# Two engines jump into their main program ahead of their first waits; early numbering and list move in front of TensorE's own groups

## The chip, the cores and the metric

The kernel runs on the 8 cores of one Trainium2 chip. Each core computes 512 of 4096 output rows with its own engines: TensorE (PE; PEld is its weight load), VectorE (DVE), ScalarE (ACT), GpSimd (POOL), and SyncE (SP), which only issues transfers here. No core talks to another. The metric is device time in microseconds of the slowest core.

## What is computed

```python
def _L0_gnn_ref(x, adj, W, b):
    a = (adj == 1).astype(x.dtype)
    deg = jnp.sum(a, axis=1, keepdims=True)
    agg = jnp.einsum('ij,jf->if', a, x) / deg
    return agg @ W.T + b

def _L1_gnn_ref(h, adj, W, a):
    Wh = h @ W
    a1, a2 = (a[:F_OUT, 0], a[F_OUT:, 0])
    e = leaky_relu((Wh @ a1)[:, None] + (Wh @ a2)[None, :], negative_slope=0.2)
    e = jnp.where(adj > 0, e, NEG_INF)
    return jax.nn.elu(jax.nn.softmax(e, axis=1) @ Wh)

x = layernorm(x + _L0_gnn_ref(x, adj, L0_gnn_W, L0_gnn_b))
x = layernorm(x + _L1_gnn_ref(x, adj, L1_gnn_W, L1_gnn_a))
```

`x` is 4096 x 128 float32, `adj` 4096 x 4096 int32 with about one entry in a thousand set, symmetric, with a full diagonal. The second layer needs the first layer's rows only for nodes that a core's own 512 nodes reach.

## The kernel before

**Own part.** Each core has the nodes in an order that puts its own 512 first. SyncE issues, in this order, the small `w0t`, the four tiles `xt` of the transposed features (512 KB each), and the eight own tiles `own_t` of the adjacency columns (1 MB each) into five slots. The sixth to eighth own tile wait until VectorE and ScalarE have read the slot that they use (lines 357 to 361). VectorE derives a power-of-two scale from all `xt` tiles (`scale_part`). TensorE projects the features in eight groups (`project_group`, L624). ScalarE writes the high half of each projected group (`high_part`, L491), VectorE the low half (`low_part`, L871); TensorE needs both to reuse its PSUM banks and for its own groups (`own_group`, L635, 16 matmuls each), which sum over an own tile after VectorE has turned it into 0 and 1 (`own_binary`, L878).

**Which nodes are reached.** In the same loop ScalarE (`find_reached`, L502) and VectorE (L885) find for each node whether an own node reaches it. From these flags VectorE and TensorE make a list of reached nodes: VectorE sums flags (`flag_nodes`), TensorE numbers them with three small matmuls (`number_slots`, L644 to L646), VectorE places them (`place_nodes`, L908 to L932), TensorE lists them (`list_nodes`, L654), and VectorE writes the index (`index_nodes`, L942). This is done twice: early, for the first two tiles (EARLY_GROUPS = 2), and late, for all seven. The early list lets GpSimd start the first two gathers; these also wait until the seventh own tile has landed.

**Rounds.** A gather brings the records of 128 reached nodes, 4736 words each (2.42 MB), in two indirect DMAs (L415, L417). Five records fit. A round turns a record with TensorE (L715), aggregates it (L729), and carries through the second layer. There are twelve rounds here. The end is the softmax's division, ELU and the last layer norm.

**Order and waits.** Each engine runs its instructions strictly in the order written; a wait stops all that stand behind it. DMAs run on queues of their own once issued. The program text of each engine is laid out in blocks: a short opening, then blocks for a rare case ("wide") and for more than twelve rounds ("many"), then the usual block. `rounds` ends an engine's opening with a branch to the usual block (`eng.br(f"usual_{name}")`, L314), where `before()` comes first: `own_part` on ScalarE and `first_gathers` on GpSimd. On ScalarE the opening holds the wait for `w0t`, an `Abs` of it (L481), the wait for the first `xt` tile and the transfer `w1_all` (L483), the wait for the last `xt` tile and the transfers `b0` and `x_own` (L485, L486). On GpSimd it holds the constants and the addition of `x_own` and `b_rows` (L402).

## Time and profile before

| | |
|---|---|
| time, three runs | 159.59, 159.98 (median), 160.83 us |
| the profiled execution's own time | 159.49 us |
| its span, slowest core (6) | 157.7 us |
| spans of the eight cores | 153.7 to 157.7 us |
| busy: PE, DVE, ACT, POOL | 74%, 76%, 42%, 37% |
| data moved by DMA | 38.54 MB, mean 244 GB/s |

A span runs from the first to the last instruction of one core; the measured time has 1.8 us more around it. Busy shares are means over stages with different limits and say little alone. In the rows, a bracket at the end is idle time of the engine just before the instruction, and what ended it; "issue" means that nothing the profile shows was waited for.

### The profile page before, as it was taken

The page shows a single profiled execution, that of the slowest core. Times are in us where ns is not written, and L with a number is a line of the kernel's source. Part 1 is how long each engine was busy: PE and PEld are TensorE (multiplying, and loading weights), DVE is VectorE, ACT ScalarE, POOL GpSimd, SP SyncE. Part 2 cuts the span into 40 slices and gives each one's busy share as a digit, 9 for nine tenths or more (in the row PEclk, how much of TensorE's full clock was granted, in tenths as well). Part 3 has the DMA queues.
Part 4 walks back from the last instruction along what each step waited for, and adds up shares of the span by engine and source line. Part 5 has one row for each costly group of instructions (what it writes and reads, how often), then busy time and mean ns, then how long its engine had stood idle before and what let it go on. Part 6 is the DMA issues. An engine that isn't in the chain of part 4 may idle for free.

```text
span 157.7 us, 2742 instructions; the slowest of 8 cores (153.7 to 157.7 us)
## 1 busy us (share of the span) xinstructions
PE 117.0 (74%) x905; PEld 101.9 (65%) x905; DVE 119.2 (76%) x303; ACT 65.5 (42%) x187; POOL 58.4 (37%) x68
## 2 busy tenths in 40 slices
PE   0093439996898287859599599999989799995800
PEld 0092339985777266747479387988979699984700
DVE  5157256979999898979875688895978788927692
ACT  3000074999400031364533735754282525646411
POOL 4000000200480188898855075968325041211012
PEclk9998555599999559999959879999999999999965
DMA  3799999799179999999999999999999930000002
GB/s 44 256 318 303 321 363 326 212 314 301 48 226 289 297 313 323 323 334 315 319 309 356 330 328 316 354 338 312 347 319 349 347 148 0 4 0 0 0 0 69
DMA packets 5928, 38.54 MB, mean 244 GB/s; under 512 B 871, under 2 KB 1384, under 8 KB 2024
## 3 DMA queue, kind: packets, MB, share of 16 engines
q0 software_dynamic: 3456, 27.07, 52.2%
q1 hardware_dynamic: 2016, 10.68, 21.6%
q10 hardware_dynamic: 434, 0.53, 1.2%
q8 instruction: 9, 0.15, 0.4%
q14 instruction: 13, 0.11, 0.2%
HBM read 40.04 MB, written 0.26 MB: 256 GB/s over the span
## 4 chain that ended last, share of the span: by engine, by line
DMA 32%; PE 23%; DVE 17%; issue 14%; POOL 6%; ACT 4%; SPq 2%; ACTq 1%; POOLq 0%; DVEq 0%
DMA arena<-rec_rest,index 26%; PE ps L729 8%; DMA arena<-xt 6%; PE ps L624 5%; PE ps L747 3%; DVE weights L932 3%; DVE own L878 3%; PE ps L635 3%; POOL arena L415 2%; PE ps L715 2%; POOL arena L417 2%; DVE a L1018 2%; SPq L354 2%; DVE reach L885 1%; PE ps L702 1%
## 5 line engine op out<-in xcount | busy, mean ns | idle before, releaser
L729 PE MATMUL ps<-xparts,a01t 128*128 128x257 f16 x384 | 51.3, 284 | 2.3 <-ACT a01t L539 2.3
L729 PEld LDWEIGHTS ps<-xparts,a01t 128*128 128x128 fp8e5 x384 | 38.9, 102 | 9.0 <-issue 2.7
L427 POOL TENSOR_TENSOR rstd<-vare,minus_half 128x1 f32<-128x1 f32 x16 | 17.6, 1105 | 37.5 <-DVE vare L1000 37.5
L539 ACT ACTIVATE a01t<-ps 128x512 f32<-128x512 f32 x24 | 13.9, 597 | 32.1 <-PE ps L715 31.9
L624 PE MATMUL ps<-w0t_sb,arena 128*128 128x128 f32 x64 | 14.0, 408 | 12.5 <-DMA arena<-xt 7.6
L715 PE MATMUL ps<-ident,a 128*128 128x128 f32 x96 | 15.2, 291 | 10.1 <-DVE a L1018 6.8
L624 PEld LDWEIGHTS ps<-w0t_sb,arena 128*128 128x128 f32 x64 | 13.2, 314 | 12.9 <-issue 12.9
L715 PEld LDWEIGHTS ps<-ident,a 128*128 128x128 f32 x96 | 11.2, 147 | 12.5 <-DVE a L1018 8.6
L635 PE MATMUL ps<-xparts,own 128*128 128x257 f16 x128 | 15.6, 280 | 1.6 <-DVE own L878 1.6
L635 PEld LDWEIGHTS ps<-xparts,own 128*128 128x128 fp8e5 x128 | 12.5, 100 | 4.0 <-DVE own L878 2.0
L502 ACT ACTIVATE a<-arena 128x512 int8<-128x512 int32 x21 | 13.0, 622 | 2.6 <-issue 2.5
L1018 DVE TENSOR_SCALAR a<-arena 128x2048 fp8e5<-128x2048 int32 x6 | 7.4, 1227 | 7.1 <-DMA arena<-rec_rest,index 7.1
L1053 DVE SCALAR_TENSOR_TENSOR weights<-weights,e2s,mask 128x512 f32<-128x512 f32 (+1 forms) x12 | 9.2, 783 | 4.2 <-ACT weights L548 4.2
L548 ACT ACTIVATE weights<-e_rows,e2s 128x512 f32<-128x512 f32 (+1 forms) x16 | 12.3, 801 | 0.2
L747 PE MATMUL ps<-whs,weights 128*128 128x129 f32 x96 | 12.1, 276 | 0.2 <-DVE weights L1065 0.2
L415 POOL DMA_INDIRECT arena<-rec_first,index x6 | 8.9, 1481 | 7.9 <-DVE mask L969 6.9
L491 ACT ACTIVATE xparts<-ps,xw_scale 128x512 f16<-128x512 f32 x8 | 5.1, 684 | 15.7 <-issue 15.7
L747 PEld LDWEIGHTS ps<-whs,weights 128*128 128x128 f32 x96 | 11.3, 192 | 0.4 <-DVE weights L1065 0.4
L402 POOL TENSOR_TENSOR x_own_sb<-x_own_sb,b_rows 128x512 f32<-128x512 f32 x1 | 1.3, 1267 | 25.1 <-DVE b_rows L865 25.1
L520 ACT ACTIVATE x1t<-ps 128x128 f32<-128x128 f32 x16 | 4.5, 279 | 14.5 <-PE ps L696 14.4
L524 ACT ACTIVATE e2s<-ps,rstd 128x2 f32<-128x2 f32 x16 | 4.2, 263 | 13.9 <-PE ps L702 13.9
L878 DVE TENSOR_SCALAR own<-arena 128x2048 int8<-128x2048 int32 x8 | 9.7, 1218 | 0.0
(135 smaller groups left out, 206.3 us busy)
## 6 DMA issues: line engine op xcount, KB each, us to landing
arena<-own_t SPq DMA_DIRECT2D x8, 1024.0 KB, 13.7
arena<-xt SPq DMA_DIRECT2D x4, 512.0 KB, 8.1
x_own_sb<-x_own ACTq DMA_DIRECT2D x1, 256.0 KB, 9.2
w_all_sb<-w_all ACTq DMA_DIRECT2D x1, 129.0 KB, 9.1
out<-arena SPq DMA_DIRECT2D x1, 128.0 KB, 1.7
out<-arena ACTq DMA_DIRECT2D x1, 128.0 KB, 2.0
arena<-rec_first,index POOLq DMA_INDIRECT x6, 24.0
arena<-rec_rest,index POOLq DMA_INDIRECT x6, 25.7
```

The lines of the kernel that those rows point to most:

```text
L415: pool.indirect_dma_start(rec_in(k)[:, 0:REC_FIRST], None, rec_first[:, :], where, **bound).then_inc(rec_landed[s], 16)
L427: nc.gpsimd.tensor_tensor(rstd[:, c % OT:c % OT + 1], vare[:, c % OT:c % OT + 1], minus_half[:, 0:1], ALU.pow).then_inc(rstd_ready, 1)
L502: nc.scalar.activation(junk[:, b], own_in[:, i % IN_SLOTS, b], ACT.Relu, accum_out=reach[:, (q - 1) * NB + b:(q - 1) * NB + b + 1]).then_i ...
L539: nc.scalar.activation(a01t[:, k % 2, half * N // 8:(half + 1) * N // 8].bitcast(F32), ps[:, 2 + half, :], ACT.Copy).then_inc(copied, 1)
L548: nc.scalar.activation(weight[:, c % 2, cols], e1_rows[:, cols], ACT.Relu, bias=e2a_minus[:, c:c + 1], scale=e2[:, c:c + 1]).then_inc(weig ...
L624: mm = nc.tensor.matmul(ps[:, XW_BANK + q % XW_BANKS, b * F:(b + 1) * F], xt_sb[:, (q * NB + b) * P:(q * NB + b + 1) * P], w0t_sb[:], star ...
L635: mm = nc.tensor.matmul(ps[:, OWN_BANKS[c], 0:XW], own01[:, q * NB + b, c * P:(c + 1) * P].bitcast(F8), xparts[:, q * NB + b, :], start=(i ...
L715: mm = nc.tensor.transpose(ps[:, 2 + half, j * P:(j + 1) * P], words[:, j * P:(j + 1) * P], ident[:])
L729: mm = nc.tensor.matmul(ps[:, 4 + k % 2, 0:XW], a01t_tiles[:, k % 2, q, :, b], xparts[:, q * NB + b, :], start=(q == 0 and b == 0), stop=( ...
L747: mm = nc.tensor.matmul(att_ps(t), prob_of(c)[:, t * P:(t + 1) * P], whs[:, c, :], start=(c == first and t % ATT == 0), stop=(c == last), ...
L878: nc.vector.tensor_scalar(own01[:, q * NB:(q + 1) * NB, :].rearrange("p b i -> p (b i)"), own_in[:, i % IN_SLOTS].rearrange("p b i -> p (b ...
L1018: nc.vector.tensor_scalar(a01[:, k % 2, HALF:N].bitcast(F8), adj[:, HALF:N], 1.0, -1.0, ALU.is_equal, ALU.mult, saturate=False).then_inc(b ...
```

## The change

Three moves, and one added instruction.

- ScalarE: all of its opening goes from before the branch into the first lines of `own_part`, behind the branch. In front of the branch stand now a wait for two memsets of GpSimd and an `Abs` of one column into a new scratch tile `warm`.
- GpSimd: the addition of `x_own` and `b_rows` and three waits go from before the branch to the start of `first_gathers`.
- TensorE: the early numbering comes ahead of own group 1 instead of behind it, the early list ahead of own group 2 instead of behind it. The late numbering stays ahead of own group 6.

```diff
@@ gpsimd @@
-            pool.wait_ge(small_landed, 16)
-            pool.wait_ge(b_rows_ready, 1)
-            nc.gpsimd.tensor_tensor(xb_own[:], x_own_sb[:], b_rows[:]...).then_inc(xb_own_ready, 1)
-
...
-            pool.wait_ge(norm_consts, 2)
...
             def first_gathers():
+                pool.wait_ge(norm_consts, 2)
+                pool.wait_ge(small_landed, 16)
+                pool.wait_ge(b_rows_ready, 1)
+                nc.gpsimd.tensor_tensor(xb_own[:], x_own_sb[:], b_rows[:]...).then_inc(xb_own_ready, 1)
                 pool.wait_ge(early_counted, 1)
@@ scalar @@
-            act.wait_ge(w_landed, 16)
-            nc.scalar.activation(w0_abs, w0t_sb[:], ACT.Abs).then_inc(x_top_ready, 1)
-            act.wait_ge(xt_landed[0], 16)
-            act.dma_start(w1_all_sb[:, 0:2 * F + 2], w1_all).then_inc(w1_landed, 16)
-            act.wait_ge(xt_landed[NQ // 2 - 1], 16)
-            act.dma_start(b0_sb[:], b0).then_inc(b_landed, 16)
-            act.dma_start(x_own_sb[:], x_own).then_inc(small_landed, 16)
+
+            act.wait_ge(norm_consts, 2)
+            nc.scalar.activation(warm[:], minus_half[:, 0:1], ACT.Abs)
...
             def own_part():
+                act.wait_ge(w_landed, 16)
+                nc.scalar.activation(w0_abs, w0t_sb[:], ACT.Abs).then_inc(x_top_ready, 1)
+                act.wait_ge(xt_landed[0], 16)
+                act.dma_start(w1_all_sb[:, 0:2 * F + 2], w1_all).then_inc(w1_landed, 16)
+                act.wait_ge(xt_landed[NQ // 2 - 1], 16)
+                act.dma_start(b0_sb[:], b0).then_inc(b_landed, 16)
+                act.dma_start(x_own_sb[:], x_own).then_inc(small_landed, 16)
                 act.wait_ge(ones_ready, 1)
@@ tensor @@
                 for i in range(NQ - 1):
-                    if i == NQ - 2:
-                        number_slots(1, NK)
-                    own_group(i)
                     if i == EARLY_GROUPS - 1:
                         number_slots(0, EARLY_GROUPS * NB)
                     elif i == EARLY_GROUPS:
                         list_nodes(0, EARLY_GROUPS * NB, EARLY)
+                    elif i == NQ - 2:
+                        number_slots(1, NK)
+                    own_group(i)
                 own_group(NQ - 1)
```

ScalarE before, from the start of its program (the last row is the branch to the usual block):

```order
L478 UNCONDITIONAL_BRANCH
L481 ACT_TABLE_LOAD
L481 ACTIVATE early_rec<-w0t_sb 128x128
L483 DMA w_all_sb<-w_all 128x258
L485 DMA b_sb<-b 1x128
L486 DMA x_own_sb<-x_own 128x512
L314 UNCONDITIONAL_BRANCH
```

ScalarE now, from the start, and then from the start of its usual block (L324 is the end of the block ahead of it; nearly 490 rows lie between the two pieces):

```order
L477 UNCONDITIONAL_BRANCH
L481 ACT_TABLE_LOAD
L481 ACTIVATE warm<-minus_half 128x1
L315 UNCONDITIONAL_BRANCH
...
L324 UNCONDITIONAL_BRANCH
L502 ACTIVATE early_rec<-w0t_sb 128x128
L504 DMA w_all_sb<-w_all 128x258
L506 DMA b_sb<-b 1x128
L507 DMA x_own_sb<-x_own 128x512
L486 ACTIVATE xparts<-ps,xw_scale 128x4x128 x4
```

The `Abs` of `w0t` and the three transfers stand behind the branch instead of ahead of it. The one table load stays at the start.

TensorE before, from its last projection groups to the late numbering (`own` is the own tile as 0 and 1, L635 an own group of 16 matmuls):

```order
L624 MATMUL ps<-w0t_sb,arena 128x128 x8
L635 MATMUL ps<-xparts,own 128x257 x32
L644 MATMUL ps<-flag,before 128x8
L645 MATMUL ps<-flag_before,ones 128x8
L646 MATMUL ps<-flag_cum,ones 128x1
L635 MATMUL ps<-xparts,own 128x257 x16
L654 MATMUL ps<-weights 128x2 x8
L635 MATMUL ps<-xparts,own 128x257 x48
```

TensorE now, the same stretch:

```order
L626 MATMUL ps<-w0t_sb,arena 128x128 x8
L637 MATMUL ps<-xparts,own 128x257 x16
L646 MATMUL ps<-flag,before 128x8
L647 MATMUL ps<-flag_before,ones 128x8
L648 MATMUL ps<-flag_cum,ones 128x1
L637 MATMUL ps<-xparts,own 128x257 x16
L656 MATMUL ps<-weights 128x2 x8
L637 MATMUL ps<-xparts,own 128x257 x64
```

One own group instead of two stands ahead of the early numbering, two instead of three ahead of the early list, and four behind the list instead of three before the late numbering.

## Rows read from the trace of the kernel before

**Rows 1.** Cores: span of each and mean granted TensorE clock.

```profile
core 3: 156.8 us, clock 0.891
core 5: 153.7 us, clock 0.901
core 6: 157.7 us, clock 0.881
```

**Rows 2.** The page, core 6 in 40 slices of 3.94 us: granted TensorE clock (tenths), DMA traffic.

```profile
PEclk9998555599999559999959879999999999999965
GB/s 44 256 318 303 321 363 326 212 314 301 48 226 289 297 313 323 323 334 315 319 309 356 330 328 316 354 338 312 347 319 349 347 148 0 4 0 0 0 0 69
```

**Rows 3.** Windows of three cores; last three columns: granted clock, DMA share, GB/s.

```profile
core 3: us, PE busy (x) PEld busy (x) DVE busy (x) ACT busy (x) POOL busy (x), PEclk, DMA share, GB/s
...
40.00:46.00 6.00, 5.67 (x52) 4.71 (x53) 5.93 (x17) 0.07 (x1) 5.11 (x4) 1.00 0.58 163
...
core 5: us, PE busy (x) PEld busy (x) DVE busy (x) ACT busy (x) POOL busy (x), PEclk, DMA share, GB/s
...
40.00:46.00 6.00, 5.68 (x53) 4.71 (x52) 5.93 (x20) 0.00 (x0) 4.25 (x4) 1.00 0.82 296
...
core 6: us, PE busy (x) PEld busy (x) DVE busy (x) ACT busy (x) POOL busy (x), PEclk, DMA share, GB/s
0.00:40.00 40.00, 23.64 (x142) 21.39 (x143) 25.02 (x58) 18.43 (x49) 2.90 (x14) 0.79 0.89 276
40.00:46.00 6.00, 5.15 (x48) 4.03 (x46) 5.97 (x10) 1.06 (x4) 4.23 (x3) 1.00 0.25 68
...
60.00:120.00 60.00, 51.15 (x414) 44.42 (x412) 48.68 (x120) 28.56 (x85) 37.84 (x38) 0.94 1.00 329
```

**Rows 4.** Chain of waits of core 6 in order of time: start, duration, what.

```profile
14.02 6.40 issue
...
95.04 28.28 DMA arena<-rec_rest,index
```

**Rows 5.** Timeline of core 6: start, duration, engine, line, operation, idle before and releaser.

```profile
2.22 0.09 POOL L398 MEMSET eps_col<- 128x4 f32 x1
...
9.51 4.78 DVE L839 TENSOR_REDUCE x_top<-arena 128x1 f32<-128x1024 f32 x4 [4.97 <-issue]
...
16.59 0.15 DVE L857 TENSOR_SCALAR xw_scale<-xw_inv 128x1 f32<-128x1 f32 x1
20.51 2.43 ACT L491 ACTIVATE xparts<-ps,xw_scale 128x512 f16<-128x512 f32 x4 [15.70 <-issue]
...
26.01 0.63 ACT L502 ACTIVATE a<-arena 128x512 int8<-128x512 int32 x1 [2.47 <-issue]
...
27.95 0.75 DVE L871 SCALAR_TENSOR_TENSOR xparts<-ps,xw_scale,xparts 128x512 f16<-128x512 f32 x1 [0.71 <-ACT xparts L491]
...
30.42 4.30 PE L635 MATMUL ps<-xparts,own 128*128 128x257 f16 x32
...
34.81 0.17 DVE L908 TENSOR_TENSOR slot<-ps,far 128x8 int32<-128x8 f32 x1 [0.82 <-PE ps L646]
...
39.15 0.15 DVE L942 TENSOR_SCALAR early_index<-ps 128x2 uint32<-128x2 f32 x1
...
41.16 1.72 POOL L415 DMA_INDIRECT early_rec<-rec_first,early_index  x1 [12.50 <-issue]
...
54.51 1.97 POOL L415 DMA_INDIRECT arena<-rec_first,index  x1 [6.88 <-DVE mask L969]
```

**Rows 6.** DMA, core 6: 40 to 46 us in 40 slices; queue q14 from 14 to 20.5 us.

```profile
GB/s 0 55 0 0 0 0 0 0 0 0 0 0 0 0 0 0 0 0 0 0 0 0 0 0 0 0 0 0 0 143 215 502 72 143 72 72 430 358 287 358
...
q14 instruction: 1, 0.01, 0.3%
```

**Rows 7.** Own tiles' transfers (L361), core 6: issues, and microseconds from issue to landing.

```profile
L361 SPq DMA_DIRECT2D arena<-own_t x8: 328/449/739, 4.5 to 33.4; - x8
...
DMA to landing us min/median/max: 6.9/13.7/22.9
```

More of the change, by code:

```diff
@@ L172, in build @@
         mark = sb("mark", [P, 1], F32)
+        warm = sb("warm", [P, 1], F32)
         reach = sb("reach", [P, NK], F32)
@@ L398, in _ @@
             nc.gpsimd.memset(eps_col[:], EPS).then_inc(norm_consts, 1)
-            pool.wait_ge(small_landed, 16)
-            pool.wait_ge(b_rows_ready, 1)
-            nc.gpsimd.tensor_tensor(xb_own[:], x_own_sb[:], b_rows[:].rearrange("p (t f) -> p t f", t=1).to_broadcast(
-                [P, OT, F]), ALU.add).then_inc(xb_own_ready, 1)
             def gather(k, index=index):
@@ L431, in first_gathers @@
             def first_gathers():
+                pool.wait_ge(norm_consts, 2)
+                pool.wait_ge(small_landed, 16)
+                pool.wait_ge(b_rows_ready, 1)
+                nc.gpsimd.tensor_tensor(xb_own[:], x_own_sb[:], b_rows[:].rearrange("p (t f) -> p t f", t=1).to_broadcast(
+                    [P, OT, F]), ALU.add).then_inc(xb_own_ready, 1)
                 pool.wait_ge(early_counted, 1)
```

## The prediction

> **What bounds the kernel now.** I read the cores first [rows 1]: spans run from 153.7 (core 5) to 157.7 us (core 6, the slowest), with core 3 at 156.8. Next the 40 slices of core 6 [rows 2], 3.94 us each: from the second slice to the 32nd the DMA engines move 212 to 363 GB/s, with one hole, 48 GB/s in the eleventh from 39.4 to 43.4 us. The windows by core [rows 3] say what this hole is worth. From 60 to 120 us core 6 moves 329 GB/s at a DMA share of 1.00: there the records' gathers are the limit. Up to 40 us it moves 276 GB/s, and I take the same for cores 3 and 5, which have the same tiles to load; from 40 to 46 us core 6 moves 68, core 3 163 and core 5 296. The difference of 6 x (296 - 68) = 1.37 MB between cores 5 and 6 takes 4.2 us at 329 GB/s, and their spans differ by 4.0. The chain of waits of core 6 [rows 4] agrees: it runs over a transfer from 95.04 to 123.3 us, behind which some 34 us of computing follow. So the end moves with the start of the gather stream, and the question is what sets that start.
>
> The timeline [rows 5] follows it back. GpSimd issues the first gather at 41.16, about 1.9 us behind the early index (39.15 plus 0.15), and the finer DMA view [rows 6] shows no traffic until its 30th slice of 0.15 us, at 44.35: 3.2 us from issue to packets. The index comes out of a dense VectorE sequence, which started late because ScalarE did. VectorE has the scale at 16.74 (16.59 plus 0.15), but ScalarE makes its first high part at 20.51. It had nothing to wait for by then; it had jumped just before 14.02, where 6.40 us of "issue" begin [rows 4]. In just that stretch one packet of the instruction queue q14 moved [rows 6]. I read this as ScalarE standing without its program until the packet came through a loaded DMA. VectorE shows the same behind its own jump: 4.97 us of "issue" ahead of its row at 9.51. The Trainium skill, "Runtime: NRT & Kernel Launch", section "Instruction fetch mechanics", says that a taken branch out of the window held makes the engine wait for a DMA fetch; by that rule, the trace agrees, with its 6.40 us.
>
> **Part 1, ScalarE's jump.** It moves from 14.0 to about 2.4 us: behind GpSimd's last memset, at 2.22 [rows 5], and an `Abs` of one column that keeps the table load ahead of the branch. The fetch now lasts at least 2.0 us and at most 6.40 us (the two stops seen are 4.97 and 6.40; nothing excludes the full one, and the lighter load at 2.4 us may shorten it). I take 5, by the nearer row at 9.51: ScalarE goes on at 7.4, at worst 8.8. What is behind it now: `w0_abs`, wanted by TensorE only after VectorE's four reductions, which end at 14.29 (9.51 plus 4.78); the `w1_all` transfer, which waits for the first `xt` tile as before and is wanted after the second set of projections; `b0` and `x_own`, which wait for the last `xt` tile as before. All of it is hidden. Gain on the path: 20.51 against 16.74 plus 0.1, so **3.7 us**.
>
> A second stop follows: ScalarE waits 2.47 us of "issue" ahead of its row at 26.01 [rows 5], in the middle of a loop without waits. VectorE's low part at 27.95 then waits 0.71 us for ScalarE. With the jump early the second page has some 10 us to come, so the stop goes: **0.7 us**, at least 0. The same section of the skill calls crossing a block boundary mostly hidden; by it this 0.7 would stay, the index would come at 34.8 instead of 34.1, and the forecast would hold all the same, as the next part of the sum shows. The row names no other releaser, so I take the row.
>
> **Part 2, numbering ahead of own group 1.** On TensorE the early numbering stands behind 32 own matmuls (30.42, 4.30 us), and VectorE waits 0.82 us for it at 34.81. It now stands behind 16 of them, 2.15 us earlier, so the wait goes: **0.8 us** here. On cores whose TensorE ran those matmuls at full clock there is no such wait, so the part is worth 0 to 0.8. The list's move ahead of own group 2 brings VectorE nothing, since the index is read only at 39.15, behind other work; TensorE instead waits for VectorE's placing, 1 to 2 us, and the own groups behind it slip by that. Their cover: the late numbering, which I find 0.6 us later against the shifted schedule, still under VectorE's last own tile.
>
> **Part 3, GpSimd's jump.** Its addition waited for `b_rows`, which TensorE and VectorE make before the low part at 27.95, and the jump came right behind; the first gather followed 12 us later, at 41.16, and its bracket of 12.50 us covers any stop of 4.97 or 6.40. Worth 0. With the index 5 us earlier that cover would shrink to about 7 us, hardly more than the longest stop seen; the early jump takes this away.
>
> **The sum.** Early index: 3.7 + 0.7 + 0.8 = 5.2 us earlier, at 34.1. What is late next are the own tiles. First gathers also wait for the seventh. The last of eight is issued at 33.4 and, if it takes the shortest time shown, lands 6.9 us behind, 40.3 [rows 7]. Tiles 6 to 8 are issued when slots come free, which moves 3.7 to 5 us ahead and fills the dip of 212 GB/s in the eighth slice [rows 2] (118 GB/s below 330 over 3.94 us, 0.46 MB, 1.4 us). So the eighth lands at about 39, the seventh at about 36, the gather is issued at 36.5, and its packets come at 39.7: the stream starts 4.6 us earlier than at 44.35. With the hole filled, each core reaches 11.05 MB (40 x 276) at 39.3 and has 6.7 us left to 46 at 300 to 331 GB/s, 13.1 to 13.3 MB. Core 6 has 11.45 MB now, so it gains (13.1 - 11.45)/0.329 = 5.0 us, to 152.7. Core 3 has 40 x 0.276 + 6 x 0.163 = 12.02 MB and gains 3.3, to 153.5. Core 5 has 12.82 MB and gains 0.9, to 152.8. The slowest is then core 3 at 153.5. The profiled execution took 159.49 against its span of 157.7, 1.8 more, so 155.3. The median of the runs is 159.98, 0.5 above the profiled one; I leave that in the range. **Forecast 155.3 us**, chance 0.70. Its own range: 153.6 (core 3 gains 5.0 like core 6) to 157.2 (0.5 for the median, 0.7 and 0.8 left out, which come off the index but partly not off the stream).
>
> **Rivals.**
> *The tiles hold the gathers.* If the own tiles don't come faster, the seventh lands at 36.8 (the eighth's 40.3 less 1.05 MB at 300 GB/s) and the gathers' packets queue with the eighth until 40.3. Then the stream starts 2 us earlier on core 6, and 1 us on core 3, whose hole is smaller: slowest 155.8 (core 3; core 6 is at 155.7), time 157.6. For it: cores with an early start move no more than 289 to 296 GB/s there. Against: the dip of 212. Chance 0.12.
>
> *The change doesn't do what it says.* The stop would be the first work behind the jump, not the fetch, or the page fetched at 2.4 would not be kept over the waits. 159.5. Against: VectorE's stop ends in work of quite another kind. Chance 0.09.
>
> *TensorE stays at half clock, slower than before.* TensorE's clock is granted at 5 tenths, the level of 1.2 GHz, from 15.8 to 31.5 us [rows 2]; the new idle time ahead of the list might keep it there. Own groups 2 to 5 stand before the late numbering; 2.15 us each at present, they cost at most twice that, 8.6 us more. The third gather, now at 54.51, is due at 49.5 and its packets at 52.7; it has slack until the two early records (4.85 MB at 329 GB/s, 14.7 us) are through at 54.4: 1.7 us. Beyond it each microsecond is a hole: 8.6 - 1.7 = 6.9, time 162.2. It makes the kernel slower than before from 1.7 + 4.2 = 5.9 us on. Against: the work that TensorE has between the scale and the own groups comes 3.7 us earlier and is no shorter, so the clock should rise no later than now. Chance 0.05.
>
> *The early fetches delay VectorE's.* ScalarE's and GpSimd's requests at 2.4 stand ahead of VectorE's at 4.5 in the same queue. If served one after another at 4.9 us each, VectorE starts 9 us later than 9.51 and the scale with it; net of 3.7 that is 5.6 slower, 165.1; it decides above 3.7. Against: at 2.4 us only the small `w0t` and the first `xt` tiles are under way, and the first slice shows 44 GB/s [rows 2]. Chance 0.04.
>
> **How the numbers follow.** This kernel's runs tell 1% (158.4 to 161.6) from no change. Forecast and first rival are faster by more: 0.82. The second is within 1%: 0.09. The last two: 0.09. The range, 153.5 to 158.1, holds the forecast's own range and the first rival and leaves out 0.18 plus the edges.
>
> **What would show it.** ScalarE's first row of the own part below 9 us; its first high part within 0.3 of the scale, on every core; no "issue" of 2 us in its reach loop; the scale still at 16.7; the early index at 34 to 35; no slice under 200 GB/s between 4 and 120 us; 40 to 46 us at 300 GB/s on all cores. `b0` is a small doubt: it is issued at 13 us as now, while TensorE wants it 3.7 us earlier; a stop of TensorE there would lower the sum. The forecast is wrong if the hole persists, or if it is filled and the spans stay, since then computing and not the stream sets the end.

## The result, and the profile after

The changed kernel takes **158.01 us** (median of four runs, 156.67 to 158.48), the kernel before beside it 160.27 (159.59 to 160.83): ratio 0.9855, 95% interval 0.981 to 0.990. Timed a second time, on another occasion (experiment 13), the ratio was 0.9918, interval 0.988 to 0.996. So it is faster, by 0.8 to 1.5%, about the bound of 1% that the prediction set, where 2.9% were forecast. The profiled execution took 158.25 us. Cores, after:

```profile
core 3: 156.5 us, clock 0.872
core 4: 156.0 us, clock 0.873
core 5: 152.2 us, clock 0.910
core 6: 151.4 us, clock 0.915
```

Core 6, the slowest before [rows 1], is now the fastest; core 3 gained 0.3 us. The slices of core 3, the slowest now, 3.91 us each ([rows 2] shows core 6):

```profile
PEclk9997555996999559999959869999999999998675
GB/s 40 271 292 339 325 292 342 350 322 253 82 319 240 285 318 322 332 336 333 312 343 329 334 337 337 328 336 330 327 334 348 327 123 4 0 0 0 0 0 69
```

The hole in the eleventh slice is still there: 82 GB/s, where core 3 itself had 36 before. Core 3 had no dip in its eighth slice before either (295 GB/s); core 6, which had 212 there and 48 in the hole, has 377 and 185 now. The windows of core 3, columns as in [rows 3]:

```profile
40.00:46.00 6.00, 6.00 (x58) 5.24 (x57) 5.82 (x20) 0.00 (x0) 4.06 (x4) 1.00 0.68 223
60.00:120.00 60.00, 51.34 (x418) 44.95 (x417) 48.71 (x118) 29.16 (x89) 39.36 (x37) 0.94 1.00 333
```

From 40 to 46 us the core moves 223 GB/s (163 before), not the 300 that the forecast needed; the eight cores move 142 to 366. The timeline of core 3 says why; columns as in [rows 5]:

```profile
2.35 0.20 ACT L481 ACTIVATE warm<-minus_half 128x1 f32<-128x1 f32 x1 [0.26 <-POOL eps_col L399]
9.22 0.31 ACT L502 ACTIVATE early_rec<-w0t_sb 128x128 f32<-128x128 f32 x1 [6.68 <-issue]
9.25 5.49 ACTq L504 DMA_DIRECT2D w_all_sb<-w_all  x1
14.78 0.59 ACTq L506 DMA_DIRECT2D b_sb<-b  x1
17.07 0.15 DVE L859 TENSOR_SCALAR xw_scale<-xw_inv 128x1 f32<-128x1 f32 x1
17.31 2.43 ACT L486 ACTIVATE xparts<-ps,xw_scale 128x512 f16<-128x512 f32 x4 [7.77 <-DVE xw_scale L859]
19.02 3.75 PE L626 MATMUL ps<-w0t_sb,arena 128*128 128x128 f32 x16 [1.18 <-DVE xparts L873]
23.64 0.59 PE L670 MATMUL ps<-w_all_sb 128*128 128x2 f32 x2 [0.88 <-DMA w_all_sb<-w_all]
25.20 0.74 DVE L873 SCALAR_TENSOR_TENSOR xparts<-ps,xw_scale,xparts 128x512 f16<-128x512 f32 x1
28.14 1.27 POOL L429 TENSOR_TENSOR x_own_sb<-x_own_sb,b_rows 128x512 f32<-128x512 f32 x1 [25.83 <-DMA x_own_sb<-x_own]
28.25 1.19 DVE L894 TENSOR_SCALAR flag<-reach 128x8 f16<-128x8 f32 x1
30.00 1.95 PE L637 MATMUL ps<-xparts,own 128*128 128x257 f16 x16
32.14 0.15 DVE L910 TENSOR_TENSOR slot<-ps,far 128x8 int32<-128x8 f32 x1
33.98 0.84 PE L656 MATMUL ps<-weights 128*128 128x2 f16 x8 [2.03 <-DVE weights L934]
34.69 2.52 PE L637 MATMUL ps<-xparts,own 128*128 128x257 f16 x11
36.45 0.15 DVE L944 TENSOR_SCALAR early_index<-ps 128x2 uint32<-128x2 f32 x1
```

The row at 34.69 is cut off by the end of its view at 37 us: it has the first 11 of 64 matmuls.

ScalarE's first high part now starts 0.1 us behind the end of the scale (17.31 against 17.22), where it stood 3.8 us behind it on core 6 [rows 5]; that holds on all eight cores. But the `w1_all` transfer, which ScalarE issued in 0.38 us before, now takes 5.49 us to issue (5.0 to 6.1 on the eight cores), and the transfer only starts behind that. TensorE is through with its projections at 22.77 and waits for `w1_all` until 23.64; behind it stand `b_rows`, VectorE's next low part (25.20), and the index. The chain of waits of core 3 has the transfer in it:

```profile
9.25 14.35 DMA w_all_sb<-w_all
94.75 26.10 DMA arena<-rec_rest,index
```

On cores 1 and 5 this wait of TensorE is 2.6 to 3.0 us, for their projections end at 21.1; core 4 has none, and the mean of the eight is 1.4.

A second delay stands beside it. `x_own` is issued at 15.4, behind `w1_all` in ScalarE's queue, and lands so late that GpSimd's addition waits for it on all eight cores; in the kernel before it waited for `b_rows` on all eight. So the addition now runs while VectorE makes its flags for the early numbering. The row of VectorE at 28.25 takes 1.19 us, and the addition at 28.14 ends at 29.41, just before it (29.44). In the kernel before, and in experiments 3, 12, 14 and 15, where the addition is over by then, this row takes 0.15 to 0.16 us on every core. In the change, on each of the eight cores, one small row of VectorE in this chain takes 0.6 to 1.1 us longer than elsewhere, 0.9 on the mean, and ends 0.02 to 0.04 us behind the addition. It stands on the way to the index.

Over all eight cores the index comes at 35.9 us on the mean (38.0 before), the gathers' first packets at 41.3 (42.7), the last aggregate ends at 138.1 (140.1). These means are taken from the timelines of the eight cores, and the same three are given below for each kernel as *index*, *packets* and *aggregate*.

### The profile page after: what moved, and what is told of

Same layout as the page of the kernel before. It is cut to its first block, busy times and chain, and to the rows that moved or that the text cites. A ratio compares the mean times of both kernels' runs of the same rounds, so it can differ in the third digit from the quotient of the medians.

```text
span 156.5 us, 2743 instructions; the slowest of 8 cores (151.4 to 156.5 us)
## 1 busy us (share of the span) xinstructions
PE 119.2 (76%) x905; PEld 104.4 (67%) x905; DVE 120.3 (77%) x303; ACT 65.9 (42%) x188; POOL 60.1 (38%) x68
## 4 chain that ended last, share of the span: by engine, by line
DMA 37%; PE 24%; DVE 14%; issue 14%; POOL 6%; ACT 2%; POOLq 0%; DVEq 0%
DMA arena<-rec_rest,index 25%; DMA w_all_sb<-w_all 9%; PE ps L731 8%; PE ps L637 6%; PE ps L749 5%; POOL arena L411 3%; DVE weights L934 3%; DMA w0t_sb<-w0t 2%; PE ps L717 2%; DVE a L1020 2%; DVE xparts L873 1%; POOL arena L413 1%; POOL xb L454 1%; PE ps L704 1%; PE ps L656 1%
## 5 line engine op out<-in xcount | busy, mean ns | idle before, releaser
L731 PE MATMUL ps<-xparts,a01t 128*128 128x257 f16 x384 | 52.3, 288 | 2.3 <-ACT a01t L541 2.3
L731 PEld LDWEIGHTS ps<-xparts,a01t 128*128 128x128 fp8e5 x384 | 39.4, 103 | 9.5 <-issue 2.7
L421 POOL TENSOR_TENSOR rstd<-vare,minus_half 128x1 f32<-128x1 f32 x16 | 18.7, 1168 | 36.5 <-DVE vare L1002 36.5
L637 PE MATMUL ps<-xparts,own 128*128 128x257 f16 x128 | 16.4, 291 | 0.0
L637 PEld LDWEIGHTS ps<-xparts,own 128*128 128x128 fp8e5 x128 | 13.1, 104 | 2.5
L749 PE MATMUL ps<-whs,weights 128*128 128x129 f32 x96 | 13.5, 299 | 0.0
L749 PEld LDWEIGHTS ps<-whs,weights 128*128 128x128 f32 x96 | 12.9, 215 | 0.0
L411 POOL DMA_INDIRECT arena<-rec_first,index x6 | 9.4, 1568 | 7.8 <-DVE mask L971 7.1
L1055 DVE SCALAR_TENSOR_TENSOR weights<-weights,e2s,mask 128x512 f32<-128x512 f32 (+1 forms) x12 | 8.6, 727 | 4.4 <-ACT weights L550 4.3
L522 ACT ACTIVATE x1t<-ps 128x128 f32<-128x128 f32 x16 | 4.5, 280 | 14.4 <-PE ps L698 14.3
L1020 DVE TENSOR_SCALAR a<-early_rec 128x2048 fp8e5<-128x2048 int32 x6 | 7.6, 1266 | 1.8 <-DMA early_rec<-rec_rest,early_index 1.2
## 6 DMA issues: line engine op xcount, KB each, us to landing
x_own_sb<-x_own ACTq DMA_DIRECT2D x1, 256.0 KB, 12.6
```

Source lines behind the costliest of these rows:

```text
L411: pool.indirect_dma_start(rec_in(k)[:, 0:REC_FIRST], None, rec_first[:, :], where, **bound).then_inc(rec_landed[s], 16)
L421: nc.gpsimd.tensor_tensor(rstd[:, c % OT:c % OT + 1], vare[:, c % OT:c % OT + 1], minus_half[:, 0:1], ALU.pow).then_inc(rstd_ready, 1)
L637: mm = nc.tensor.matmul(ps[:, OWN_BANKS[c], 0:XW], own01[:, q * NB + b, c * P:(c + 1) * P].bitcast(F8), xparts[:, q * NB + b, :], start=(i ...
L731: mm = nc.tensor.matmul(ps[:, 4 + k % 2, 0:XW], a01t_tiles[:, k % 2, q, :, b], xparts[:, q * NB + b, :], start=(q == 0 and b == 0), stop=( ...
L749: mm = nc.tensor.matmul(att_ps(t), prob_of(c)[:, t * P:(t + 1) * P], whs[:, c, :], start=(c == first and t % ATT == 0), stop=(c == last), ...
L1020: nc.vector.tensor_scalar(a01[:, k % 2, HALF:N].bitcast(F8), adj[:, HALF:N], 1.0, -1.0, ALU.is_equal, ALU.mult, saturate=False).then_inc(b ...
```

## Experiments

The theory after the result: the early jump has only moved ScalarE's second stop, from the reach loop into `w1_all`'s issue, where TensorE pays for it. (The second delay above, by `x_own`, was not part of it.) Its rivals were that address borders in the program set the stop; that the stop is not what keeps the gain away; and that other parts of the change carry it.

### 1 and 2: other addresses

```diff
             def wide_pass(n):
+                for _ in range(12):
+                    nc.scalar.activation(warm[:], minus_half[:, 0:1], ACT.Copy)
                 nc.scalar.activation(f2a[:], f2[:], ACT.Copy, scale=ALPHA).then_inc(f2a_ready, 1)
```

> The changed kernel with 12 instructions more in ScalarE's block for the rare case, which never runs; they only shift the addresses of the usual block. Theory (page): the 5.0 to 6.1 us that the transfer w1_all now takes to issue are the wait for the second page of ScalarE's program, whose border falls just behind the first two instructions of the usual block. 12 instructions further on, the border is passed: w1_all issues in 0.4 us, b0 at about 13, w1_all lands before 18, TensorE waits for neither, the early index comes at 34 to 35 us on all cores instead of 34.8 to 37.0, time about 156.0 against the change's 158.0. Rival (queue): a transfer that ScalarE issues at 7 to 10 us waits 5 us for the descriptors of SyncE's tiles; then nothing moves: issue 5 to 6 us, 158.0.

> The same with 64 never-run instructions. Page theory: if a page holds 128 instructions (8192 bytes of the q14 packets over 64), the usual block starts in the middle of a page, some 60 instructions before the next border, which is then some way into the reach loop (the loop has about 7 instructions per tile); by then the next page has long come. As with 12: issue 0.4 us, 156.0. Queue rival: nothing moves, 158.0.

The diff is that of experiment 1; experiment 2 has 64 for 12. Measured: 0.9879 (0.979 to 0.997) and 0.9885 (0.984 to 0.993); `w1_all`'s issue takes 5.2 to 6.35 and 5.1 to 6.4 us. Moving ScalarE's block by 12 or 64 instructions changes nothing that can be measured. As experiment 11 will show, this did not test borders well, because the issue is held for a reason of its own.

### 3: the three transfers on SyncE

```diff
@@ sync @@
+            sp.dma_start(w1_all_sb[:, 0:2 * F + 2], w1_all).then_inc(w1_landed, 16)
+            sp.dma_start(b0_sb[:], b0).then_inc(b_landed, 16)
             for i, q in enumerate(OWN_ORDER):
+                if i == 2:
+                    sp.dma_start(x_own_sb[:], x_own).then_inc(small_landed, 16)
@@ scalar, own_part @@
-                act.wait_ge(xt_landed[0], 16)
-                act.dma_start(w1_all_sb[:, 0:2 * F + 2], w1_all).then_inc(w1_landed, 16)
-                act.wait_ge(xt_landed[NQ // 2 - 1], 16)
-                act.dma_start(b0_sb[:], b0).then_inc(b_landed, 16)
-                act.dma_start(x_own_sb[:], x_own).then_inc(small_landed, 16)
```

> The changed kernel, with w1_all and b0 issued by SyncE behind the xt tiles, and x_own behind the second own tile, instead of by ScalarE. Both theories: TensorE finds w1_all and b0 landed (before 16 us), and the early index is at 34 to 35 us on all cores, time about 156.0. They differ on ScalarE: by the page theory a stop of some microseconds can stand elsewhere in its first instructions, hidden before the scale; by the queue rival there is none. If the end is not moved by the index at all (a third view: TensorE's own pace sets the end), the time stays at 158.0.

Measured: 0.980 (0.971 to 0.989); index 33.0, packets 39.6, aggregate 136.3. Timeline of core 3:

```profile
17.32 3.75 PE L625 MATMUL ps<-w0t_sb,arena 128*128 128x128 f32 x16 [2.00 <-DVE xparts L872]
20.87 0.42 PE L669 MATMUL ps<-w_all_sb 128*128 128x2 f32 x2
35.52 2.60 POOL L415 DMA_INDIRECT early_rec<-rec_first,early_index  x1 [11.73 <-DMA arena<-own_t]
```

TensorE goes from its projections to `w_all` without a wait, and the index comes 2.9 us earlier than with the change, and 1 us earlier than either theory expected. The scale itself came 0.3 us earlier in this execution; counted from the scale the index gains 2.6 us. The edit removes both delays, that of `w1_all` and that of `x_own`: GpSimd's addition is released by `b_rows` again and starts at 22.2 to 23.4 us, ahead of VectorE's flags. From the rows of the change, some 1.4 us of the gain are TensorE's wait and some 0.7 to 0.9 the row held beside the addition; no run separates the two. SyncE also issues `w1_all` at 3.7 to 5.0 us, earlier than the kernel before did. The packets gain only 1.7 us of it: the first gather now waits for an own tile, as its bracket says.

### 4: TensorE's move alone

```diff
@@ the kernel before, tensor @@
-                    if i == NQ - 2:
-                        number_slots(1, NK)
-                    own_group(i)
                     if i == EARLY_GROUPS - 1:
                         number_slots(0, EARLY_GROUPS * NB)
                     elif i == EARLY_GROUPS:
                         list_nodes(0, EARLY_GROUPS * NB, EARLY)
+                    elif i == NQ - 2:
+                        number_slots(1, NK)
+                    own_group(i)
```

> The kernel before with TensorE's move alone (early numbering ahead of own group 1, early list ahead of own group 2). My sum: 0 to 0.8 us earlier index, on the cores whose early projections run at half clock (in the profile before, cores 0, 3 and 6: VectorE's wait of 0.8 us for the numbering goes), nothing on the others: 159.7 to 160.3. Rival: TensorE's idle time ahead of the list lowers its clock and delays the late numbering: 161 or more.

Measured: 1.0019 (0.997 to 1.006); index 37.6, packets 42.8. Nothing.

### 5: work ahead of the transfer

```diff
             def own_part():
+                for j in range(1, 25):
+                    nc.scalar.activation(warm[:, j:j + 1], minus_half[:, 0:1], ACT.Abs)
                 act.wait_ge(w_landed, 16)
```

> The changed kernel with 24 more one-column Abs at the start of ScalarE's usual block, ahead of the wait for w0t. It asks what ScalarE's second stop hangs on. Theory (second fetch): ScalarE goes on behind its jump with a first piece of program, and needs a second piece, a packet of q14, some 5 us after; the w1_all issue only happened to be the place. Then the stop of 4 to 6 us shows as issue ahead of one of the fillers or of the Abs of w0t, ScalarE goes on at 13 to 15 us, and the w1_all issue takes 0.4 to 0.7 us as before the change; w1_all lands as late as in the changed kernel. Rival (the transfer itself): issuing a DMA from a place behind the jump is slow, or the issue waits for loaded DMA queues; then the fillers run without a stop, 24 x about 0.2 us, and the w1_all issue still takes 5 us or more, ending at 14.5 to 19. Time 157 to 160 by either.

One run: 162.99 us, slower than either expected. ScalarE of core 3:

```profile
8.62 1.04 ACT L502 ACTIVATE warm<-minus_half 128x1 f32<-128x1 f32 x10 [6.07 <-issue]
14.43 0.58 ACT L502 ACTIVATE warm<-minus_half 128x1 f32<-128x1 f32 x5 [4.77 <-issue]
14.87 4.99 ACTq L506 DMA_DIRECT2D w_all_sb<-w_all  x1
```

Both were half right. A stop of 4.0 to 5.6 us does come among plain instructions, behind the tenth on all eight cores, so there is a second fetch that no transfer causes. And the transfer's issue still takes 4.7 to 5.8 us, a third stop.

### 6 and 7: ScalarE's jump alone, GpSimd's jump alone

Edits: the kernel before with the change's `@@ scalar @@` part alone, and with its `@@ gpsimd @@` part alone.

> The kernel before with ScalarE's move alone (opening behind the jump, one-column Abs ahead of it); GpSimd and TensorE as before. Theory: this part carries the whole gain of the change. First high part within 0.3 us of the scale on all cores, w1_all issue 5 to 6 us, early index at 35.5 to 36.5 on the mean of the cores (38.0 before, 35.9 with the whole change), time 0.982 to 0.990 of before, as the whole change. Rival: GpSimd's jump adds something once the index comes earlier, since its own stop of 5 to 6 us then reaches the path; then the first gathers here come later than with the whole change by 1 us or more and the ratio is 0.992 or above.

> The kernel before with GpSimd's move alone. Theory: worth nothing, ratio 0.995 to 1.005, early index at 38, first packets of the gathers at 42.7 on the mean. Rival: the earlier fetch request stands ahead of VectorE's or ScalarE's in the queue of instructions and makes them later (scale later than 16.4 by over 0.5 us, ratio above 1.005), or it frees a fetch from the loaded stretch at 20 to 30 us and makes the rest earlier (ratio below 0.995).

Measured: 1.0006 (0.997 to 1.004) and 1.0021 (0.998 to 1.006). Experiment 6 is the surprise: index 36.3, nearly as early as with the whole change (35.9), but packets 42.5. Its rival held. GpSimd, core 1:

```profile
28.81 1.28 POOL L403 TENSOR_TENSOR x_own_sb<-x_own_sb,b_rows 128x512 f32<-128x512 f32 x1 [26.50 <-DMA x_own_sb<-x_own]
40.13 2.45 POOL L416 DMA_INDIRECT early_rec<-rec_first,early_index  x1 [10.03 <-issue]
```

The transfer of `x_own`, queued behind the slow issue of `w1_all`, lands late, so GpSimd adds at 28.81 (26.36 on this core before) and only then jumps. Two packets of q14 follow, ending at 34.5 and 38.4, the second 8.3 us behind the end of the addition; the index is there at 37.10, the gather starts at 40.13. On the mean it starts 3.0 us behind the index (2.0 before, 2.2 with the whole change).

### 8: only `w1_all` on SyncE

```diff
@@ sync @@
+            sp.dma_start(w1_all_sb[:, 0:2 * F + 2], w1_all).then_inc(w1_landed, 16)
@@ scalar, own_part @@
-                act.wait_ge(xt_landed[0], 16)
-                act.dma_start(w1_all_sb[:, 0:2 * F + 2], w1_all).then_inc(w1_landed, 16)
```

> The changed kernel with the w1_all transfer alone issued by SyncE, behind the last xt tile; b0 and x_own stay on ScalarE behind its jump. Theory (w1_all landing late held TensorE, and with it VectorE's low part and the index): w_a at 21 to 22 us, early index at 32.5 to 33.5 on the mean as where all three transfers were moved, time 0.975 to 0.985 of before; ScalarE's second stop is still there and shows ahead of or in the b0 issue, hidden unless it ends behind the scale (16.3). Rival 1: x_own or b0 in the queue of ScalarE matter, so the index stays at 34.5 or later. Rival 2: the stop moves to b0's issue and is counted from there (13.2 plus 5 us = 18), so ScalarE is 1.5 to 2 us late for its first high part, and the index comes at 34.5 to 35.5.

Measured: 0.981 (0.974 to 0.988); index 34.0, packets 40.4, aggregate 137.7. Nearly the gain of experiment 3. The time is within what was expected; the index is 0.5 us later than expected, between the theory and its rivals. The scale came 0.6 us later here than in experiment 3 (16.6 against 15.9), and counted from the scale the index is only 0.3 later. `x_own` lands earlier than in the change too: the addition starts at 23.5 to 26.0 us (26.5 to 28.8 there) and still meets VectorE's flags on cores 1, 2, 5 and 7. So this run does not measure `w1_all` by itself either. The first issue behind the jump is now that of `b0`. ScalarE of core 1:

```profile
12.57 2.82 ACTq L505 DMA_DIRECT2D b_sb<-b  x1
15.43 0.36 ACTq L506 DMA_DIRECT2D x_own_sb<-x_own  x1
```

and of core 0:

```profile
14.04 0.53 ACTq L505 DMA_DIRECT2D b_sb<-b  x1
```

On core 1 a packet of q14 ends at 14.4, after this issue has begun; on core 0 the last had ended at 12.6.

### 9 and 10: the change without TensorE's, without GpSimd's part

Edits: the changed kernel with the order of TensorE as before; with GpSimd's addition and waits back in front of its jump.

> The changed kernel without TensorE's move: ScalarE's and GpSimd's jumps early, early numbering and list behind their own groups as before. Alone, ScalarE's jump brought 0 (1.0006), GpSimd's 0 (1.0021), TensorE's 0 (1.0019), together they bring 1.2 to 1.5%. Theory: the gain is that of the pair of jumps. With ScalarE's alone the first gather stood 3.0 us behind the index on cores 1, 3, 5 and 7, because GpSimd's own jump came at 28 to 30 us and its second packet landed at 37.2 to 38.1 us; with GpSimd's jump early it stands 2.0 us behind. So here the first gathers' packets come at 41.3 to 41.9 us on the mean of the cores (41.3 with the whole change, 42.5 with ScalarE's alone) and the ratio is 0.984 to 0.992. Rival: TensorE's move is what carries it once the index is early; then packets come at 42.2 or later and the ratio is 0.995 or above.

> The changed kernel without GpSimd's move: its addition stands ahead of the jump again. Theory (the pair of jumps): GpSimd jumps at 28 to 30 us, its packets land at 33 and 38 us, the first gather stands 3 us or more behind the index on most cores, packets of the gathers at 42.3 or later on the mean, ratio 0.996 to 1.004. Rival (TensorE's move carries it): packets at 41.3 to 41.8, ratio 0.984 to 0.992.

Measured: 0.9903 (0.985 to 0.996), index 36.3, packets 41.6; and 0.9974 (0.993 to 1.001), index 36.3, packets 43.2. The start of the packets tells the two apart (41.6, near the 41.3 of the whole change, and 43.2, no earlier than before it); the intervals of the times overlap. By the packets the pair of jumps carries the gain; without GpSimd's the first gather starts 3.5 us behind the index and nothing is left that can be measured.

### 11: more work ahead of the transfer

Edit: that of experiment 5 with 64 instead of 24.

> The changed kernel with 64 one-column Abs instead of 24 at the start of ScalarE's usual block. With 24, ScalarE stopped after 10 of them for 4 to 5.6 us, and a third time for 4.7 to 5.8 us inside the w1_all issue. Theory (pieces of program, counted in instructions): the third stop comes at a place in the program and not at the transfer, so here it stands among the fillers, some 15 to 35 of them behind the second, and the w1_all issue either is short (0.4 to 0.7 us) or meets a fourth stop. Rival (the transfer): fillers 11 to 64 run without a stop, and the w1_all issue takes 4.7 us or more again. Time 163 to 168 by either, since each stop puts the first high part back.

One run: 163.85 us. ScalarE of core 3, then the queues of its DMA from 17.5 to 18.4 us:

```profile
8.64 1.04 ACT L502 ACTIVATE warm<-minus_half 128x1 f32<-128x1 f32 x10 [6.09 <-issue]
14.29 4.31 ACT L502 ACTIVATE warm<-minus_half 128x1 f32<-128x1 f32 x45 [4.61 <-issue]
18.43 0.83 ACTq L506 DMA_DIRECT2D w_all_sb<-w_all  x1
```

```profile
q14 instruction: 1, 0.01, 4.0%
```

Neither expectation holds. The stop behind the tenth filler stands where it stood with 24; fillers 11 to 64 run without another, so the place in the program did not make the third stop (the rows show 45 of them, the last nine follow behind 18.43). Nor is it 4.7 us again: the issue, begun 3.5 us later than in experiment 5, takes 0.83 us here (0.8 to 2.0). What stays fixed is its end. The packet of q14 in this window ends at 18.32 and the issue at 19.26; in the changed kernel, experiment 5 and experiment 11, all 24 cores, the issue ends 0.6 to 1.4 us behind the end of a packet of q14. Together with experiment 8 this reads: **the first transfer that is issued behind a jump waits until the fetch that is then under way has landed**, while plain instructions already there run on. It is a reading of times that agree: q14 carries the fetches of several engines, and no row says whose packet it is.

### 12: first gathers behind the sixth own tile

```diff
@@ experiment 3, gpsimd @@
-                        pool.wait_ge(own_landed[(NQ - 2) % IN_SLOTS], 16 * ((NQ - 2) // IN_SLOTS + 1))
+                        pool.wait_ge(own_landed[(NQ - 3) % IN_SLOTS], 16 * ((NQ - 3) // IN_SLOTS + 1))
```

> The kernel with the three transfers on SyncE (0.980 of before) and one edit more: the first gathers wait for the sixth own tile instead of the seventh. There the index came at 33.0 us and the first gather was issued at 35.5 to 37.3, released by the seventh own tile. Theory: that wait now holds the stream back; without it the gather is issued at 34.7 to 35.3, packets come at 38.0 to 38.6 on the mean (39.6 with the wait) and the ratio is 0.972 to 0.978. Rival: the packets queue behind the seventh and eighth own tile, or take from them, so that VectorE and ScalarE get the last tiles later and the third gather comes later; then the ratio stays at 0.978 to 0.985, or is worse.

Measured: **0.9713** (0.968 to 0.975), slightly better than the theory's bound; index 33.6, packets 38.3. Core 4, the slowest: its index, its first gather, its traffic.

```profile
33.82 0.14 DVE L943 TENSOR_SCALAR early_index<-ps 128x2 uint32<-128x2 f32 x1
35.82 1.72 POOL L415 DMA_INDIRECT early_rec<-rec_first,early_index  x1 [10.87 <-issue]
...
GB/s 56 218 284 345 326 335 324 337 343 305 258 238 308 307 340 334 319 312 321 346 348 325 325 292 367 327 318 318 361 325 324 297 51 4 0 0 0 0 0 70
```

The hole is closed: no slice between the second and the 32nd is under 218 GB/s.

### 13 to 15: the change and the best version side by side

Edits: 13 none (the changed kernel); 14 none against experiment 12; 15 that kernel with TensorE's order as before.

> The changed kernel itself, unedited, beside the next two on one chip. Its first ratio was 0.9855, with an interval of 0.981 to 0.990, and the two copies with instructions that never run gave 0.988 and 0.9885. Theory: 0.984 to 0.990, early index at 35.6 to 36.2 us and first packets of the gathers at 40.8 to 41.5 us on the mean. Rival: the gain depends on the chip, as how long a packet of q14 takes does; then it lies outside 0.982 to 0.992.

> The kernel with the three transfers on SyncE and the first gathers behind the sixth own tile, once more, beside the changed kernel itself. Theory: the stream starts 3 us earlier than in the changed kernel (38.3 against 41.3 on the mean), so it is faster than the changed kernel by 1.3 to 2 per cent; ratio to before 0.968 to 0.976. Rival: the first figure (0.9713) was a lucky one and the ratio is that of the kernel with the wait for the seventh tile, 0.978 to 0.983.

> The same kernel with early numbering and list behind their own groups again, as before the change. With the index at 33.6 and the gathers at once behind it, what TensorE's order gives the index reaches the stream. Theory: TensorE numbers 1.9 to 2.2 us later here, VectorE waits 0.5 to 1 us for it, index at 34.1 to 34.8, ratio 0.002 to 0.006 above that of the kernel with TensorE's move. Rival: TensorE now runs its own groups at full clock and is never the later one, so both orders give the same index within 0.3 us and the same time within 0.002.

| | ratio | interval | index | packets | aggregate |
|---|---|---|---|---|---|
| 13, the change | 0.9918 | 0.988 to 0.996 | 36.4 | 41.4 | 138.7 |
| 14, the best version | 0.9764 | 0.971 to 0.982 | 33.6 | 38.6 | 135.9 |
| 15, TensorE as before | 0.9831 | 0.976 to 0.990 | 34.6 | 39.5 | 136.8 |

Experiment 13 came out 0.002 above what its theory expected, just inside the bounds outside which its rival was to lie, and its index 0.2 us later than expected; experiment 14 is just above its theory's upper end (0.976). The same kernels gave 0.9855 and 0.9713 when first timed, so a ratio here is known to some 0.006. The best version is 1.6% faster than the change. TensorE's move is worth 0.95 us of the index here (1.1 counted from the scale). Core 4 of experiment 15:

```profile
26.97 3.99 PE L636 MATMUL ps<-xparts,own 128*128 128x257 f16 x32
31.05 0.17 DVE L909 TENSOR_TENSOR slot<-ps,far 128x8 int32<-128x8 f32 x1 [1.19 <-PE ps L647]
```

VectorE waits 1.19 us for the numbering behind 32 own matmuls. In time the two are 0.007 apart, with intervals that overlap, so the index shows it and the time does not settle it.

## Why the prediction was right and wrong

**Direction and place: right.** The stop of 6.40 us [rows 4] was ScalarE without its program, the early jump removes it from the path, and the end follows the start of the gathers' stream. In the means of before, the change, and experiments 3 and 12, the packets start at 42.7, 41.3, 39.6 and 38.3 and the last aggregates end at 140.1, 138.1, 136.3 and 136.5: most of an earlier start arrives at the end. Experiment 14, with packets at 38.6, ends at 135.9, so one execution's mean is good to about 0.5 us.

**Part 1, ScalarE's jump: the failed step.** The 3.7 us at the first high part came as forecast (20.1 to 16.5 on the mean of the cores). The stop behind the jump was 4.7 to 7.9 us, 6.0 on the mean, where 5 were taken and 6.40 set as the most; on cores 3 and 7 ScalarE's first row came at 9.22 and 10.40, behind the 9 us that were to show the forecast. The scale came later still, so this cost nothing at the first high part. What failed is the sentence "All of it is hidden" about the work behind the jump, with "the second page has some 10 us to come, so the stop goes". The second fetch did not start with the first but behind it, and ended at 11.9 to 14.7 us; the `w1_all` transfer, due at 9.25, had to wait for it. I checked when `w1_all` is wanted against when it *was* issued, not against an issue that comes behind a second stop, although the second stop stood in [rows 5] (2.47 us ahead of 26.01). The same sentence had `x_own` hidden; it lands late behind `w1_all`, and GpSimd's addition then holds a row of VectorE on the way to the index. In the change these two cost about 1.4 and 0.9 us on the mean of the cores. Experiments 3 and 8 measure the miss as a whole: with `w1_all` elsewhere the index comes 2.9 and 1.9 us earlier than in the change (2.6 and 2.3 counted from the scale). In experiment 3 it comes 5.0 us earlier than before, where 5.2 were forecast; in the change it was 2.1. The doubt was put on `b0`, the neighbour of the two transfers that mattered.

The Trainium skill, "Runtime: NRT & Kernel Launch", section "Instruction fetch mechanics", has the stall behind a taken branch, and the crossing into the next block mostly hidden. The trace agrees on the first. If the stop behind the tenth instruction of experiment 5 is such a crossing, it was not hidden right behind a jump: 4.0 to 5.6 us were measured, and the measurement decides.

**Part 2, TensorE's order: its size depends on the rest.** The 0.8 us are not there alone (experiment 4: 1.0019) nor measurable in the change (0.9903 without it, 0.9855 and 0.9918 with it), where other delays come first. Once those are gone they are: 0.95 us in experiment 15. The prediction's lower bound was 0, its chosen value the upper one.

**Part 3, GpSimd's jump: "Worth 0" was wrong inside the sum.** The text added that the cover of 12.50 us [rows 5] would shrink to about 7 once the index is early, "hardly more than the longest stop seen". Behind GpSimd's jump too two packets of q14 come, the second 8.3 us behind it in experiment 6, so cover was missing at once: without this part the change brings 0.3% (experiment 10), and without TensorE's part as well nothing (experiment 6), with it 0.8 to 1.5%. Alone it brings nothing (7), as forecast.

**The stream.** "What is late next are the own tiles" held: the brackets of the first gather name `own_t` on four cores in the change and on all of them in experiment 3. In experiment 3, where the index comes as early as forecast, the gathers start at 36.2 and their packets at 39.6 on the mean; the sum had 36.5 and 39.7, for core 6. Its slowest core spans 154.0 us, where the sum had 153.5. But the sum's gain of 4.6 us at the packets is core 6's, which was nearly the last to start (44.4, mean 42.7); on the mean experiment 3 gains 3.1. Its ratio of 0.980 is short of the 0.971 forecast, which lies at the end of its interval. The wait for the seventh tile, which the sum counted with half a microsecond, costs 1.3 us of the start (39.6 to 38.3, experiment 12).

**The rivals.** *Early fetches delay VectorE's*: the scale comes at 16.25 on the mean (16.36 before); did not happen. *TensorE stays at half clock*: happened in part. On core 3 own group 1 ran at full clock (30.00, 1.95 us for 16 matmuls); then TensorE was idle for 2.03 us ahead of the list, and behind it the first 11 matmuls of own group 2 took 2.52 us, 0.23 each. The granted clock of this core is 0.50 from 35 to 37 us, the level of 1.2 GHz, and 1.00 again from 38. The four own groups there took 8.9 to 9.0 us on cores 0, 2, 3, 4 and 7, and 7.5 on the other three. Little of these 1.5 us arrives: the third gather comes 15.4 to 15.5 us behind the end of the index on the five cores and 15.2 on the three. The idle time is the one that the prediction named. Without TensorE's move (experiment 9) it is 0.1 to 0.4 us, and the third gather comes 15.2 us behind the index on every core. *The change doesn't do what it says*: no; the first high part follows the scale on all cores. *The tiles hold the gathers* gave the nearest time (157.6), but the tiles held the first gather on only four cores and the late index did the rest, so that was luck in the main.

## What to carry to other kernels

In these runs a jump cost ScalarE two fetches, one behind the other, and the first transfer issued behind it waited for the second. So when a jump is pulled forward, look at each transfer behind it, the later ones in its queue too: those that others wait for belong on an engine that does not jump. A transfer that lands late also moves the work that waits for it, and that work can then get in the way of another engine. And cover is shared: three parts of this change measured zero alone, and two of them together made the gain, so a term that is "hidden" must be priced again with the other terms in place.

## What the runs showed of the hardware

A second fetch ends 5 to 6 us behind the first. In experiment 5 it is needed behind as few as ten instructions, and 4.0 to 5.6 us of it lie bare. An issue of a transfer that takes 0.4 to 0.6 us otherwise took up to 6.1 us in the change (6.8 in experiment 9) while that fetch was under way; I know its end (0.6 to 1.4 us behind the packet), not what in the engine makes it wait. Why ScalarE got only ten instructions from the first fetch in experiments 5 and 11 stays open.

A small instruction of VectorE that takes 0.15 to 0.17 us by itself took 0.7 to 1.3 us beside GpSimd's addition of 128 x 512, and ended 0.02 to 0.04 us behind it, on all eight cores of the change. Not every row is held so: in the kernel before, `xparts` took its 0.75 us beside the addition too, and `own` (1.22 us) took 1.37 in experiment 3 and 2.06 on core 2 of experiment 10. The rows do not say what makes VectorE wait.

Some cores also end slower, and no edit here explains which. Behind the last aggregate the cores need 15.3 to 15.6 us, or else 16.5 to 16.8. In the change cores 0, 3 and 4 needed the longer time, three of the four slowest. Core 3, the windows of its end and two pieces of its chain of waits:

```profile
128.00:140.00 12.00, 12.00 (x110) 11.04 (x109) 8.12 (x23) 6.26 (x17) 2.12 (x3) 1.00 0.01 2
140.00:156.50 16.50, 6.39 (x39) 5.71 (x37) 10.65 (x45) 5.45 (x18) 1.82 (x3) 0.72 0.05 16
```

```profile
122.81 1.79 PE ps L749 x16
143.73 4.33 PE ps L749 x24
```

The granted clock is 1.00 to 140 us and 0.72 on the mean behind it, and the last 24 matmuls take 4.33 us, 0.18 each, against 0.11 at full clock (16 in 1.79 us): 1.6 us more. One to five cores had it in the other kernels' executions, none in that of before. Part of this belongs to the shorter end as well; in the change the longer one costs 1.2 us (16.6 against 15.4), and nothing in the profile of before showed it.
